# Expert loop unrolled over eight tiles, with result rows for four tiles at once

## The edit

The loop body covers eight tiles; slots have eight buffers, weights, transposed slots and results four. The result rows of four tiles are worked out together in four operations. Expert numbers are loaded eight at a time. Weights are copied three tiles ahead, slots transposed and copied two ahead. The PSUM banks of the transposed slots go from two to four.

```diff
-QUAD = 4
+UNROLL, RING, ROWS_AT = 8, 4, 2
+SLOTS_AHEAD, WEIGHTS_AHEAD = 2, 3
...
-        xt_ps = [bank(i, P) for i in range(2)]
+        xt_ps = [bank(i, P) for i in (0, 1, 6, 7)]
...
-                    wait_apart(sp, dest_step, 3 * (n - QUAD + 1))
-                    sp.dma_start(xg[i], slots_v[bass.ds(row[i], 1)].rearrange("o p w -> p (o w)")).then_inc(xg_loaded[i], 16)
+                    wait_apart(sp, dest_step, 4 * (2 * p + i // RING - 1))
+                    wait_apart(sp, xt_full, n - UNROLL + 1)
+                    sp.dma_start(xg[:, i, :], slots_v[bass.ds(row[i], 1)].rearrange("o p w -> p (o w)")).then_inc(xg_loaded[i], 16)
...
             def quad(p, first, last):
-                for i in range(QUAD):
-                    if i < QUAD - 1:
-                        transpose_slots(p, i + 1)
+                for i in range(UNROLL):
+                    if i < UNROLL - SLOTS_AHEAD:
+                        transpose_slots(p, i + SLOTS_AHEAD)
...
-            def result_rows(p, i):
-
-                n = QUAD * p + i
-                dve.wait_ge(xg_loaded[i], 16 * (p + 1))
-                nc.vector.scalar_tensor_tensor(own_row[i % 2], xg[i][:, D:D + TOP], own_c[:, bass.ds(n, 1)], xg[i][:, D + SLOTS:],
-                                               ALU.is_equal, ALU.mult).then_inc(dest_step, 1)
-                dve.wait_ge(dest_step, 3 * n + 1)
-                nc.vector.tensor_reduce(dest_f[i % 2], own_row[i % 2], AX.X, ALU.add).then_inc(dest_step, 1)
-                dve.wait_ge(dest_step, 3 * n + 2)
-                ge(dve, y_sent[i], 16 * p)
-                nc.vector.tensor_scalar(dest_i[i], dest_f[i % 2], float(OUTSIDE), None, ALU.add).then_inc(dest_step, 1)
+            def result_rows(p, h):
+
+                g = 2 * p + h
+                for i in range(RING):
+                    dve.wait_ge(xg_loaded[RING * h + i], 16 * (p + 1))
+                mine = xg[:, RING * h:RING * (h + 1), :]
+                nc.vector.tensor_tensor(own_row, mine[:, :, D:D + TOP],
+                                        own_c[:, bass.ds(RING * g, RING)].unsqueeze(2).to_broadcast([P, RING, TOP]),
+                                        ALU.is_equal).then_inc(dest_step, 1)
+                dve.wait_ge(dest_step, 4 * g + 1)
+                nc.vector.tensor_tensor(own_row, own_row, mine[:, :, D + SLOTS:], ALU.mult).then_inc(dest_step, 1)
+                dve.wait_ge(dest_step, 4 * g + 2)
+                nc.vector.tensor_reduce(dest_f, own_row, AX.X, ALU.add).then_inc(dest_step, 1)
+                dve.wait_ge(dest_step, 4 * g + 3)
+                for i in range(RING):
+                    ge(dve, y_sent[i], 16 * (g - 1))
+                nc.vector.tensor_scalar(dest_i[h], dest_f, float(OUTSIDE), None, ALU.add).then_inc(dest_step, 1)
...
             def quad(p, first, last):
-                for i in range(QUAD):
-                    if i < QUAD - 1:
-                        take_slots(p, i + 1)
+                for i in range(UNROLL):
+                    if i < UNROLL - SLOTS_AHEAD:
+                        take_slots(p, i + SLOTS_AHEAD)
                     elif not last:
-                        take_slots(p + 1, 0)
-                    result_rows(p, i)
+                        take_slots(p + 1, i + SLOTS_AHEAD - UNROLL)
+                    if i == ROWS_AT:
+                        result_rows(p, 1)
+                    elif i == ROWS_AT + RING and not last:
+                        result_rows(p + 1, 0)
                     if i > 0:
                         take_results(p, i - 1)
                     elif not first:
-                        take_results(p - 1, QUAD - 1)
+                        take_results(p - 1, UNROLL - 1)
                     if i == 0:
-                        expert = experts_of(QUAD * p + 2, QUAD - 2 if last else QUAD)
-                    if i < QUAD - 2:
-                        take_weights(p, i + 2, expert[i])
+                        expert = experts_of(UNROLL * p + WEIGHTS_AHEAD, UNROLL - WEIGHTS_AHEAD if last else UNROLL)
+                    if i < UNROLL - WEIGHTS_AHEAD:
+                        take_weights(p, i + WEIGHTS_AHEAD, expert[i])
                     elif not last:
-                        take_weights(p + 1, i + 2 - QUAD, expert[i])
+                        take_weights(p + 1, i + WEIGHTS_AHEAD - UNROLL, expert[i])
```

More of the change, by code:

```diff
@@ L258, in post_ln_stack @@
         weights = carve(EXPERTS, WGT)
-        w_t = [carve(WGT) for _ in range(QUAD)]
+        w_t = [carve(WGT) for _ in range(RING)]
         e_cst = carve(2 * SLOT_TILES + REGION_TILES)
@@ L269, in post_ln_stack @@
         tile_row = carve(SLOT_TILES).bitcast(mybir.dt.int32)
-        xg = [carve(ROW) for _ in range(QUAD)]
-        xgT = [carve(P) for _ in range(2)]
+        xg = carve(UNROLL, ROW)
+        xgT = [carve(P) for _ in range(RING)]
         hid = [carve(FT, P) for _ in range(2)]
[L273 to L276, removed]
+        own_row = carve(RING, TOP)
+        dest_f = carve(RING)
+        dest_i = [carve(RING).bitcast(mybir.dt.int32) for _ in range(2)]
+        y_t = [carve(D) for _ in range(RING)]
         f_st = [carve(TPC, 6) for _ in range(2)]
@@ L418, in post_ln_stack @@
         sent = sem("rows_sent")
-        xg_loaded = [sem(f"slots_loaded{j}") for j in range(QUAD)]
+        xg_loaded = [sem(f"slots_loaded{j}") for j in range(UNROLL)]
         w_ready, xt_full, xt_ready = sem("tile_weights_ready"), sem("slots_transposed"), sem("slotsT_ready")
@@ L422, in post_ln_stack @@
         y_full, y_ready, dest_step = sem("expert_out_full"), sem("expert_out_ready"), sem("result_row_steps")
-        y_sent = [sem(f"results_sent{j}") for j in range(QUAD)]
+        y_sent = [sem(f"results_sent{j}") for j in range(RING)]
         yk_loaded = [sem(f"results_loaded{j}") for j in range(2)]
@@ L596, in load_slots @@
             def load_slots(p, first, last):
-                row = nc.values_load_multi_w_load_instructions(tile_row[0:1, bass.ds(QUAD * p, QUAD)], engines=[mybir.EngineType.SP],
+                row = nc.values_load_multi_w_load_instructions(tile_row[0:1, bass.ds(UNROLL * p, UNROLL)], engines=[mybir.EngineType.SP],
                                                                min_val=0, max_val=ALL_TILES - 1,
                                                                skip_runtime_bounds_check_because="it counts tiles up to the last region")[1]
-                for i in range(QUAD):
-                    n = QUAD * p + i
-                    wait_apart(sp, dest_step, 3 * (n - QUAD + 1))
-                    sp.dma_start(xg[i], slots_v[bass.ds(row[i], 1)].rearrange("o p w -> p (o w)")).then_inc(xg_loaded[i], 16)
-            pairs(sp, load_slots, SLOT_TILES // QUAD)
-            for i in range(QUAD):
-                sp.wait_ge(y_sent[i], 16 * SLOT_TILES // QUAD)
+                for i in range(UNROLL):
+                    n = UNROLL * p + i
+                    wait_apart(sp, dest_step, 4 * (2 * p + i // RING - 1))
+                    wait_apart(sp, xt_full, n - UNROLL + 1)
+                    sp.dma_start(xg[:, i, :], slots_v[bass.ds(row[i], 1)].rearrange("o p w -> p (o w)")).then_inc(xg_loaded[i], 16)
+            pairs(sp, load_slots, SLOT_TILES // UNROLL)
+            for i in range(RING):
+                sp.wait_ge(y_sent[i], 16 * SLOT_TILES // RING)
             res_v = results.rearrange("(t p k) d -> p t (k d)", p=P, k=TOP)
@@ L1013, in transpose_slots @@
             def transpose_slots(p, i):
-                n = QUAD * p + i
+                n = UNROLL * p + i
                 pe.wait_ge(xg_loaded[i], 16 * (p + 1))
-                ge(pe, xt_ready, n - 1)
-                nc.tensor.transpose(xt_ps[i % 2], xg[i][:, 0:D], ident).then_inc(xt_full, 1)
+                ge(pe, xt_ready, n - RING + 1)
+                nc.tensor.transpose(xt_ps[i % RING], xg[:, i, 0:D], ident).then_inc(xt_full, 1)
             def up(p, i):
-                n = QUAD * p + i
+                n = UNROLL * p + i
                 pe.wait_ge(w_ready, n + 1)
@@ L1024, in up @@
                 for m in range(FT):
-                    last = nc.tensor.matmul(h_ps[i % 2][:, m, :], w_t[i][:, m * P:(m + 1) * P], xgT[i % 2],
+                    last = nc.tensor.matmul(h_ps[i % 2][:, m, :], w_t[i % RING][:, m * P:(m + 1) * P], xgT[i % RING],
                                             start=True, stop=True)
@@ L1033, in down @@
                 for k in range(FT):
-                    last = nc.tensor.matmul(y_tps[i % 2], hid[i % 2][:, k, :], w_t[i][:, FF + k * D:FF + (k + 1) * D],
+                    last = nc.tensor.matmul(y_tps[i % 2], hid[i % 2][:, k, :], w_t[i % RING][:, FF + k * D:FF + (k + 1) * D],
                                             start=k == 0, stop=k == FT - 1)
@@ L1038, in quad @@
             def quad(p, first, last):
-                for i in range(QUAD):
-                    if i < QUAD - 1:
-                        transpose_slots(p, i + 1)
+                for i in range(UNROLL):
```

(84 more changed lines are left out.)

## The computation

```python
def _L1_ffn_ref(x, keys, w1, b1, w2, b2, rw, rb):
    diff = x[:, :, None, :] - keys
    dist2 = jnp.sum(diff * diff, axis=-1)
    logits = -dist2 + jnp.einsum('bld,ed->ble', x, rw) + rb
    topv, topi = jax.lax.top_k(logits, TOP_K)               # TOP_K = 4
    w = jax.nn.softmax(topv, axis=-1)
    hidden = jax.nn.gelu(jnp.einsum('bld,efd->blef', x, w1) + b1, approximate=False)
    exp_out = jnp.einsum('blef,edf->bled', hidden, w2) + b2
    sel = jnp.take_along_axis(exp_out, topi[..., None], axis=2)
    return jnp.sum(w[..., None] * sel, axis=2)
```

## Where the time went without the edit

| | |
|---|---|
| median of 3 runs | 3335.59 us (3333.76 to 3344.41) |
| profiled execution: its own time | 3333.85 us |
| profiled execution: span | 3332.0 us |
| mean granted TensorE clock | 0.961 |
| TensorE matmul busy | 2846.4 us (85%) |
| VectorE busy | 2346.0 us (70%) |
| ScalarE busy | 1919.9 us (58%) |
| GpSimd busy | 1656.8 us (50%) |

### One profiled run, no edit

How to read it: one execution, slowest core, us unless ns; L and a number is a source line. 1 busy time by engine, 2 the same in 40 slices (tenths; PEclk the granted TensorE clock), 3 DMA queues, 4 the chain that set the end, 5 groups by cost and what they waited for, 6 DMA issues and landing times. The chain is left out here.

```text
span 3332.0 us, 64147 instructions
## 1 busy us (share of the span) xinstructions
PE 2846.4 (85%) x18106; PEld 2202.2 (66%) x18106; DVE 2346.0 (70%) x4679; ACT 1919.9 (58%) x4840; POOL 1656.8 (50%) x1454
## 2 busy tenths in 40 slices
PE   6999999999899999958888888888886399999975
PEld 4666666666588888846566665666564299999961
DVE  3666666666624234339999999999998477777767
ACT  3666666666554444437767677676774155555543
POOL 1111111111145345426788888888887444444431
PEclk9999999999999999979999999999999699999987
DMA  9333333333000000023343434334342522222236
GB/s 253 88 87 87 87 87 87 87 89 86 1 1 0 0 0 0 0 76 143 123 173 129 176 124 172 129 136 169 125 177 84 160 65 63 65 65 64 66 102 182
DMA packets 269493, 317.39 MB, mean 95 GB/s; under 512 B 31951, under 2 KB 238811, under 8 KB 261120
## 3 DMA queue, kind: packets, MB, share of 16 engines
q1 hardware_dynamic: 252544, 281.58, 27.7%
q0 software_dynamic: 16896, 35.17, 3.1%
HBM read 193.36 MB, written 115.97 MB: 93 GB/s over the span
## 5 line engine op out<-in xcount | busy, mean ns | idle before, releaser
L906 PE MATMUL ps<-arena,cst 128*128 128x256 f32 x2048 | 523.9, 401 | 128.7 <-DVE arena L1554 127.9
L1996 POOL TENSOR_TENSOR arena<-arena 128x1024 f32<-128x1024 f32 x256 | 602.7, 2358 | 31.8 <-DVE ps L1544 22.2
L1544 DVE TENSOR_TENSOR_SCAN ps<-ps,arena 128x1024 f32<-128x1024 f32 x256 | 585.3, 2286 | 10.3 <-ACT ps L1264 5.1
L906 PEld LDWEIGHTS ps<-arena,cst 128*128 128x128 f32 x2048 | 394.1, 198 | 242.8 <-DVE arena L1554 172.9
L1325 ACT ACTIVATE arena<-ps,arena 128x128 f32<-128x128 f32 x1088 | 310.5, 369 | 301.0 <-PE ps L1025 301.0
L2139 POOL DMA_INDIRECT results<-arena x272 | 274.9, 1011 | 314.6 <-DVE arena L1807 193.5
L1264 ACT ACTIVATE ps<-arena 128x255 f32<-128x255 f32 x1024 | 425.9, 462 | 0.8
L1096 ACT ACTIVATE arena<-ps,arena 128x128 f32<-128x128 f32 (+1 forms) x1024 | 343.6, 437 | 2.5 <-DVE arena L1380 2.5
L1025 PE MATMUL ps<-arena 128*128 128x128 f32 x2176 | 294.3, 279 | 40.5 <-DVE arena L1783 38.7
L1554 DVE TENSOR_TENSOR arena<-ps,arena 128x1024 f32<-128x1024 f32 x256 | 312.1, 1219 | 4.7 <-PE ps L906 0.2
L1380 DVE TENSOR_REDUCE arena<-ps 128x4 f32<-128x512 f32 (+1 forms) x256 | 245.0, 957 | 87.2 <-PE ps L682 80.3
(11 more groups left out here) (215 smaller groups left out, 5432.9 us busy)
## 6 DMA issues: line engine op xcount, KB each, us to landing
arena<-bc_rows SPq DMA_DIRECT2D x64, 2048.0 KB, 9.9
gathered<-arena SPq DMA_DIRECT2D x130, 560.0 KB, 8.0
arena<-gathered SPq DMA_DIRECT2D x272, 70.0 KB
arena<-results SPq DMA_DIRECT2D x16, 1024.0 KB, 5.6
results<-arena POOLq DMA_INDIRECT x272
arena<-L_attn_x SPq DMA_DIRECT2D x32, 128.0 KB, 2.2
x_tok<-arena SPq DMA_DIRECT2D x32, 128.0 KB, 2.0
late<-x_tok SPq DMA_DIRECT2D x16, 256.0 KB, 2.7
```

Of the source, the lines that this page charges most:

```text
L906: last = nc.tensor.matmul(y_ps[h], ident, hc[q % RING_OUT][:, s, :], start=False, stop=quad == QUADS - 1 and s == SG - 1)
L1544: nc.vector.tensor_tensor_scan(dA_ps[q % 2].rearrange("p s l -> p (s l)"), dA_ps[q % 2].rearrange("p s l -> p (s l)"), dBu[q % RING_IN].re ...
L1996: nc.gpsimd.tensor_tensor(dBu[q % RING_IN], b_all[j][:, SG * quad:SG * (quad + 1), :], du_s[:, h, :].unsqueeze(1).to_broadcast([P, SG, SEQ ...
```

## Timing with the edit

Faster: a run takes 1.5% less time than it did.

The changed kernel takes 3285.73 us (median of 4 runs, 3282.03 to 3296.17) beside 3334.68 us for the kernel before (4 runs, 3333.12 to 3344.41): a ratio of 0.9852, 95% interval 0.9823 to 0.9882, 49 us less.

What follows compares the result with a forecast made beforehand. TensorE was taken to bound three tiles of each four-tile round, VectorE's expert-number load the fourth. A round going from 8.38 to 7.56 us saves 56 us over 68 rounds, minus 2 us for start and leftovers: 3281 us, between 3274 and 3300.

Steps and rivals of the forecast that it cites:

- What bounds the loop: Expert loop: TensorE bounds three tiles of four at 1.89 us; VectorE's expert-number load delays the fourth, a 2.65 us step.
- The step that was mis-sized: VectorE's load: eight numbers take at most twice 1.11 us every eight tiles, which 1.89 us more slack still fits.
- the same reckoning: Changed kernel with weights two ahead: the 0.8 us wait returns once in eight tiles, 27 us, so 3313 us.
- VectorE's room: VectorE loses three small operations per tile, the first 232 ns, and gains four per four tiles, so it can catch up.
- Slots two ahead: Expert loop: slots transposed two tiles ahead take their copy off the path too; no size given.
- The way to the other side: Grouped result rows wait for earlier writes: VectorE stands about 3 us per group, round near 8.8 us, 3360 us; slower 0.04.
- The sum: Expert loop rounds: 0.82 x 68 = 56 us less, minus 2 us for the start and leftovers, giving 3281 us.
- The start: Ahead of the loop: a third weight copy and four slot loads cost about 1 us; 2 us subtracted with leftovers.

## Review

### Why the prediction was right, and what it missed

The kernel before took 3334.68 us and the changed one 3285.73, a ratio of 0.9852 (0.9823 to 0.9882). The forecast was 3281 us, in a range of 3274 to 3300.

**What bounds the loop.** Said: TensorE sets three tiles of four at 1.89 us a tile, and once in four it waits about 0.8 us for a weight copy that stands behind VectorE's load of expert numbers. That holds: in a steady round of the kernel before, the up matmuls step 2.65, 1.97, 1.89 and 1.90 us, and once in a round they wait, by the profile for the weight copy. In the rows looked at, the last to finish was the copy of the transposed slots just behind it (0.10 us before the matmuls), which the same load holds up. After the change the up matmuls waited only at the start, and nearly all steps are 1.89 to 1.90 us.

**The main cause of the measured outcome** is that this wait is gone: the loop from first to last up matmul fell from 570.2 to 517.2 us. The change removes it in two ways at once, and each is enough for nearly all of it:

- Distance, with room on VectorE. With weights three tiles ahead, slots two ahead and rows in fours, but the list of expert numbers shifted so that the load stayed long (a gap of 2.02 us), the kernel took 3286.91 us and the loop 518.3 us.
- A shorter load. With the kernel before left as it was and only the list moved by one word, the gap behind the load fell from 1.11 to 0.40 us, and the kernel took 3291.66 us beside 3337.54; the loop 524.0 us. Loading for the tile three ahead instead of two moves the start of each load by a word too, so the change had this for nothing.

With both taken away (the changed kernel with weights two ahead and the list where it was), it was back at 3337.68 us, with slots still two ahead and rows still in fours; the loop took 567.2 us. With the list then moved by one word it took 3291.94 us, and the loop 526.1 us.

**The step that was mis-sized** is the load. Said: a copy issued three tiles ahead has one more tile of slack, and that is enough even for a load of eight numbers, at most twice the 1.11 us of four. The slack is enough: with the long load (2.02 us, near that bound) the kernel took 3286.91 us, so the forecast doesn't owe its success to the short one. But in the changed kernel itself the load left 0.69 us, shorter with eight numbers than with four. The prediction took its length to hang on how many numbers are read; it hangs as much on where the first one lies. For the changed kernel with weights only two tiles ahead, the same reckoning (the wait of 0.8 us back once in eight tiles) gave 27 us lost; the loop lost 50.0, the whole gain. And the kernel before could have had 46 us for one word.

**VectorE's room.** Said: fewer small operations let it catch up. With the rows worked out tile by tile again the kernel took 3307.34 us and the loop 530.1 us, 12.9 us more; with weights three ahead as the only change to the kernel before, VectorE itself set the pace at 7.77 us for four tiles and the loop took 529.3 us. So the operations taken away are worth about the last 12 us, no more.

**Slots two ahead.** Named in one clause, "takes that copy off the path too", without a price. In the changed kernel it counts for more than the rows: with slots one ahead it took 3324.05 us and the loop 551.2 us, 34 us more. That isn't a price of its own: the kernel before with only the weights three ahead has slots one ahead too, and its loop took 529.3 us. The load of eight numbers and the four row operations in one place hold up a slot copy that is only one tile ahead, each with one long step in eight tiles (2.36 and 2.24 us).

**The way to the other side**, waits of VectorE for the writes of an earlier group, came to little: from 2750 to 3100 us it waited for them 3 times, 5.3 us in all. The longest wait, 2.42 us, stretched one step of TensorE to 2.43 us and the next to 1.95; one of 2.09 us made two steps of 1.99 and 1.96. All that is 0.8 us. With weights two ahead and the list moved by one word it waited 24 times, 22.6 us, and the loop still took only 526.1 us. The slack of VectorE swallows most of it.

**The sum.** Forecast 56 us for the rounds less 2 for the start, 54. Measured in the traces: 53.0 us for the loop, and 51.1 us from the first slot transpose to the end. The start cost more than forecast: from first transpose to first up matmul 4.00 us instead of 2.42, and at the lower clock there (granted 0.50, so 1.2 GHz, where the first up matmul group takes 2.05 us instead of 1.06) the following tiles fell back another 0.9 us, 2.5 us in all. The rest of the way to the 49 us of the medians is put down to scatter between executions, which isn't shown in detail: in the profiled one, attention ran with a granted clock of 0.95 instead of 1.00 in one stretch, and the loop began 13.5 us late.

**What stays open.** Why the place of the first number matters. It was tried only at word 7 of 8 against 0 for eight numbers, and at 3 of 4 against 0 for four, counted from the start of the arena (the one large SBUF buffer that the kernel cuts its tiles from); which multiples count isn't shown, and that the arena itself starts at one is assumed. It is not a matter of more load instructions: the trace has one to each loop body in either place.

### What to carry to other kernels

Where an engine reads a list of numbers into registers in a tight loop, look at the gap behind the load in the timeline and try the list moved by a word or more, so that each load begins at a multiple of its count, before restructuring anything: here that alone was worth 46 us, where the whole change was worth 49. When a new look-ahead distance wins or loses more than its tile of slack is worth, check what else it moved, such as the offset of an address. What stands behind a long gap in an engine's own order (here two copies and an add) all needs the distance, so push all of it ahead, not only the one the profile names as releaser.

### What the runs showed of the hardware

The trace has the load of expert numbers from SBUF into registers of VectorE as an instruction of its own, one to a loop body (count, least/median/most ns, first and last start). Four numbers, in the kernel before and with the list moved by one word:

```profile
L1775 DVEq TENSOR_LOAD <-arena x69: 532/1054/1082, 2640.8 to 3209.3; - x69
L1777 DVEq TENSOR_LOAD <-arena x69: 340/342/780, 2644.7 to 3167.0; - x69
```

Eight numbers, in the changed kernel with weights two ahead and in the changed kernel:

```profile
L1778 DVEq TENSOR_LOAD <-arena x35: 771/1925/1985, 2652.9 to 3210.9; - x35
L1778 DVEq TENSOR_LOAD <-arena x35: 594/599/996, 2654.3 to 3164.0; - x35
```

With it, from the start of the add ahead of the load to the start of the copy behind it, between 2750 and 3050 us, where VectorE had no backlog (p counts the loop bodies):

| numbers | begins at (words from the arena's start) | load, median | add to copy, usual |
|---|---|---|---|
| 4 | 4p + 3 | 1054 ns | 1.40 us |
| 4 | 4p | 342 ns | 0.69 us |
| 8 | 8p + 7 | 1925 ns | 2.32 us |
| 8 | 8p | 599 ns | 0.99 us |

The length of a load on its place (one that begins at a multiple of its count) isn't fixed: in the changed kernel with rows tile by tile and in the one with slots one ahead, the medians for eight numbers were 730 and 712 ns. By the table, four numbers more cost 871 ns off the place, 218 ns each, and 257 ns on it, 64 ns each. The Trainium skill, page "Runtime: NRT & Kernel Launch", section "Instruction fetch mechanics", puts such a load (of registers from HBM there) at about 200 ns per register, even in bulk: the off-place figure here is near that, the on-place one about a third of it, and for a list in SBUF the measurement decides.

A weight copy three tiles ahead in a ring of four waits in this program for the add just ahead of it on the same engine. Start to start that costs 0.43 us (2903.64 to 2904.07 in the changed kernel) where the copy two ahead followed after 0.21 us (2904.74 to 2904.95 before).
